# Delta rule in a decoder: odd positions weighed by a product of two gates in one pass, upper levels scaled only where they are read

**Profiler page.** How to read it: one execution, slowest core, us unless ns; L and a number is a source line. 1 busy time by engine, 2 the same in 40 slices (tenths; PEclk the granted TensorE clock), 3 DMA queues, 4 the chain that set the end, 5 groups by cost and what they waited for, 6 DMA issues and landing times. The chain is left out here.

```text
span 385.0 us, 9031 instructions; the slowest of 8 cores (378.2 to 385.0 us)
## 1 busy us (share of the span) xinstructions
PE 306.1 (80%) x3651; PEld 205.8 (53%) x3651; DVE 222.7 (58%) x579; ACT 166.9 (43%) x340; POOL 99.4 (26%) x115
## 2 busy tenths in 40 slices
PE   7999699688856778987761776867989988878994
PEld 5456465245434465454531454646767856544982
DVE  2799540467047624468989499989792533225112
ACT  3435434435354674468861030206516334552342
POOL 3587523064033030002201548523002000001000
PEclk9999969969999999999995568699967999998999
DMA  7500000060000000020000000204121008500000
GB/s 184 105 15 3 2 4 3 11 172 4 1 0 1 2 2 2 0 77 6 1 0 2 0 2 3 31 1 71 20 42 17 3 11 238 190 0 1 2 2 27
DMA packets 35427, 12.09 MB, mean 31 GB/s; under 512 B 23984, under 2 KB 33400, under 8 KB 35386
## 3 DMA queue, kind: packets, MB, share of 16 engines
q1 hardware_dynamic: 35026, 11.24, 12.5%
q10 hardware_dynamic: 360, 0.27, 0.3%
HBM read 10.44 MB, written 1.06 MB: 30 GB/s over the span
## 5 line engine op out<-in xcount | busy, mean ns | idle before, releaser
L50 PE MATMUL psum<-idle 128*128 128x512 bf16 x162 | 47.1, 403 | 3.8 <-PEq L65 1.6
L2073 PE MATMUL psum<-dr_kq,dr_kSq 64*64 64x64 f32 (+1 forms) x640 | 26.6, 245 | 12.3 <-DVE dr_kq L2602 9.4
L2073 PEld LDWEIGHTS psum<-dr_kq,dr_kSq 64*64 64x64 f32 (+1 forms) x640 | 24.3, 152 | 15.7 <-issue 15.4
L50 PEld LDWEIGHTS psum<-idle 128*128 128x128 bf16 x162 | 15.3, 103 | 21.1 <-issue 9.6
L2421 POOL TENSOR_TENSOR dr_kSq<-dr_kSq,dr_decay 128x256 f32<-128x256 f32 x16 | 13.9, 883 | 28.2 <-PE psum L2073 28.2
L1596 DVE SCALAR_TENSOR_TENSOR dr_spent<-dr_charge 128x32 f32<-128x32 f32 x63 | 14.0, 223 | 2.1
L1592 DVE SCALAR_TENSOR_TENSOR dr_charge<-dr_spent,dr_charge 128x32 f32<-128x32 f32 x64 | 13.7, 214 | 1.8
L953 POOL TENSOR_TENSOR xattn_exp<-xattn_exp,xattn_row_inv 128x512 f32<-128x512 f32 x8 | 8.2, 1043 | 20.2 <-DVE xattn_row_inv L929 20.2
L2433 POOL TENSOR_TENSOR dr_pairs<-dr_kSq 128x512 f32<-128x512 f32 x4 | 5.0, 1275 | 32.0 <-ACT dr_kSq L2249 32.0
L256 PE MATMUL psum<-attn_k,attn_q 32*64 32x64 f32 x512 | 9.5, 226 | 3.8 <-issue 3.3
L2602 DVE TENSOR_TENSOR dr_kq<-dr_kq,dr_decay 128x512 f32<-128x512 f32 x16 | 12.5, 800 | 0.0
(11 more groups left out here) (429 smaller groups left out, 809.7 us busy)
## 6 DMA issues: line engine op xcount, KB each, us to landing
experts_w<-in_L_ffn_w_dram SPq DMA_DIRECT2D x16, 256.0 KB, 6.7
room<-in_L_attn_Wff_dram SPq DMA_DIRECT2D x3, 256.0 KB, 3.4
systems_dram<-dr_compact SPq DMA_DIRECT2D x2, 136.0 KB, 1.8
dr_system<-systems_dram SPq DMA_DIRECT2D x2, 136.0 KB, 4.1
attn_x_rows<-in_x_dram SPq DMA_DIRECT2D x1, 256.0 KB, 4.1
attn_wq_rows<-in_L_attn_Wq_dram SPq DMA_DIRECT2D x1, 256.0 KB, 5.0
attn_wk_rows<-in_L_attn_Wk_dram SPq DMA_DIRECT2D x1, 256.0 KB, 6.3
attn_wv_rows<-in_L_attn_Wv_dram SPq DMA_DIRECT2D x1, 256.0 KB, 7.4
```

Source lines behind the costliest of these rows:

```text
L50: self.nc.tensor.matmul(out, self.idle[:, :], self.idle[:, :].unsqueeze(1).to_broadcast([P, 512 // P, P]), start=True, stop=True)
L2073: last = nc.tensor.matmul(out[into[j], :, n, :], kS[x][r, n, keys], rhs[r, :, 1, :, :], start=True, stop=True)
```

**Timings so far.**

- time, median of 3 runs: 387.57 us (384.59 to 387.6)
- the profiled execution, slowest of 8 cores: 385.0 us span (cores 378.2 to 385.0)
- TensorE busy: 306.1 us, 80%
- VectorE busy: 222.7 us, 58%
- ScalarE busy: 166.9 us, 43%
- GpSimd busy: 99.4 us, 26%

**Task.**

```python
    def step(carry, ins):
        s, mem = carry
        qt, kt, vt, dt, at, bt = ins
        mem = DECAY * mem + dt
        sg = jax.nn.sigmoid(SBETA * (mem - THR))
        hard = (mem > THR).astype(mem.dtype)
        spike = sg + jax.lax.stop_gradient(hard - sg)
        mem = mem - spike * THR
        alpha = jax.nn.sigmoid(at + asp * spike)
        beta = jax.nn.sigmoid(bt[..., None] + jnp.sum(spike * bsp, -1, keepdims=True))
        active = (jnp.sum(jnp.abs(spike), -1, keepdims=True) > 0).astype(qt.dtype)
        alpha = jnp.where(active > 0, alpha, jnp.ones_like(alpha))
        beta = beta * active
        s = s * alpha[..., None]
        pred = jnp.einsum('bhk,bhkv->bhv', kt, s)
        s = s + (beta * kt)[..., None] * (vt - pred)[:, :, None, :]
        out = jnp.einsum('bhk,bhkv->bhv', qt, s)
        return ((s, mem), out)
```

**Modification.**

`weigh`, which wrote `kq` = keys and queries times alpha at all positions, becomes two passes: even positions times their own gate, and odd positions times the product of the pair's two gates (`blocks[y][1]`, made by GpSimd's `decays(y, 0)`), which includes what the level-0 scaling of `kq` did. The neighbour product reads raw odd keys and queries and even keys already scaled by the odd gate, so it comes behind GpSimd's `scale(y, 0)`. That scaling no longer waits for the neighbour sums. GpSimd leaves the last left block of levels 3 and 4 unscaled, VectorE at level 4 scales only the last 16 positions. The orders on GpSimd and VectorE change with it.

```diff
@@ -2410,15 +2410,24 @@
     def _(pool):
         def scale(x, l):
 
-            pool.wait_ge(level_ready[l], upto(x))
             if l == 0:
                 pool.wait_ge(sq_ready, upto(x))
                 pool.wait_ge(paired, upto(x))
+                pool.wait_ge(even_ready, upto(x))
             else:
+                pool.wait_ge(level_ready[l], upto(x))
                 pool.wait_ge(decays_ready[l - 1], upto(x))
-            total = blocks[x][l][:, :, :].rearrange("p n (c two) -> p (n c) two", two=2)[:, :, 1]
-            ks = half_of(kS[x], l, 0)
-            pool.tensor_tensor(ks, ks, total.unsqueeze(2).to_broadcast([P, HB * (LR >> l), 1 << l]), ALU.mult
+            if l < 3:
+                total = blocks[x][l][:, :, :].rearrange("p n (c two) -> p (n c) two", two=2)[:, :, 1]
+                ks = half_of(kS[x], l, 0)
+                pool.tensor_tensor(ks, ks, total.unsqueeze(2).to_broadcast([P, HB * (LR >> l), 1 << l]), ALU.mult
+                                   ).then_inc(kS_scaled[l], 1)
+                return
+
+            upper = LR // (1 << l) - 1
+            total = blocks[x][l][:, :, :].rearrange("p n (c two) -> p n c two", two=2)[:, :, 0:upper, 1]
+            ks = kS[x].rearrange("p n (c two l) -> p n c two l", two=2, l=1 << l)[:, :, 0:upper, 0, :]
+            pool.tensor_tensor(ks, ks, total.unsqueeze(3).to_broadcast([P, HB, upper, 1 << l]), ALU.mult
                                ).then_inc(kS_scaled[l], 1)
 
         def push_logits(y):
@@ -2442,11 +2451,10 @@
         def multiply_neighbours(y):
 
 
-            pool.wait_ge(kq_ready, upto(y))
-            pool.wait_ge(kSq_ready, upto(y))
+            pool.wait_ge(kS_scaled[0], upto(y))
             if y >= 2:
                 pool.wait_ge(level_ready[0], upto(y) - 2)
-            odd = kq[y][:, :, :].rearrange("p w (m two) -> p w m two", two=2)[:, :, :, 1]
+            odd = kSq[y][:, :, :].rearrange("p w (m two) -> p w m two", two=2)[:, :, :, 1]
             even = kSq[y][:, 0:1, :].rearrange("p w (m two) -> p w m two", two=2)[:, :, :, 0]
             pool.tensor_tensor(products[y % 2][:, :, :], odd, even.to_broadcast([P, 2, HB * T // 2]), ALU.mult
                               ).then_inc(neighbours_ready, 1)
@@ -2459,31 +2467,35 @@
             pair = blocks[x][l][:, :, :].rearrange("p n (c two) -> p (n c) two", two=2)
             pool.tensor_tensor(flat(blocks[x][l + 1]), pair[:, :, 0], pair[:, :, 1], ALU.mult).then_inc(decays_ready[l], 1)
 
-        def all_decays(x):
-            for l in range(LEVELS - 2):
+        def high_decays(x):
+            for l in range(1, LEVELS - 2):
                 decays(x, l)
 
         each((pair_up,), range(NT))
         each((push_logits,), PAIRS[1])
-        each((all_decays,), PAIRS[0])
-
+        decays(0, 0)
         scale(0, 0)
+        high_decays(0)
+        decays(1, 0)
+        scale(1, 0)
+        high_decays(1)
         scale(0, 1)
-        scale(1, 0)
         scale(1, 1)
+        decays(2, 0)
         scale(0, 2)
+        scale(2, 0)
         multiply_neighbours(2)
         scale(1, 2)
+        decays(3, 0)
+        high_decays(2)
+        scale(3, 0)
         multiply_neighbours(3)
-        all_decays(2)
         scale(0, 3)
-        scale(2, 0)
         scale(2, 1)
         scale(1, 3)
         scale(0, 4)
-        scale(3, 0)
         scale(2, 2)
-        all_decays(3)
+        high_decays(3)
         scale(3, 1)
         scale(2, 3)
         scale(1, 4)
@@ -2529,20 +2541,28 @@
             dve.scalar_tensor_tensor(alphas, gate_bank(y), 0.5, alphas, ALU.is_lt, ALU.max
                                      ).then_inc(gates_ready, 1)
 
-        def weigh(y):
+        def weigh_even(y):
             dve.wait_ge(gates_ready, upto(y))
             dve.wait_ge(kSq_ready, upto(y))
-            dve.tensor_tensor(kq[y][:, :, :], kSq[y][:, :, :], flat(alpha[y]).unsqueeze(1).to_broadcast([P, 2, HB * T]), ALU.mult
-                              ).then_inc(kq_ready, 1)
+            every = lambda m: m.rearrange("p w (m two) -> p w m two", two=2)[:, :, :, 0]
+            even = flat(alpha[y]).rearrange("p (m two) -> p m two", two=2)[:, :, 0]
+            dve.tensor_tensor(every(kq[y][:, :, :]), every(kSq[y][:, :, :]), even.unsqueeze(1).to_broadcast([P, 2, HB * LR]),
+                              ALU.mult).then_inc(even_ready, 1)
+
+        def weigh_odd(y):
+
+            dve.wait_ge(decays_ready[0], upto(y))
+            every = lambda m: m.rearrange("p w (m two) -> p w m two", two=2)[:, :, :, 1]
+            dve.tensor_tensor(every(kq[y][:, :, :]), every(kSq[y][:, :, :]),
+                              flat(blocks[y][1]).unsqueeze(1).to_broadcast([P, 2, HB * LR]), ALU.mult).then_inc(scaled[0], 1)
 
         def multiply_neighbours(y):
 
 
-            dve.wait_ge(kq_ready, upto(y))
-            dve.wait_ge(kSq_ready, upto(y))
+            dve.wait_ge(kS_scaled[0], upto(y))
             if y >= 2:
                 dve.wait_ge(level_ready[0], upto(y) - 2)
-            odd = kq[y][:, :, :].rearrange("p w (m two) -> p w m two", two=2)[:, :, :, 1]
+            odd = kSq[y][:, :, :].rearrange("p w (m two) -> p w m two", two=2)[:, :, :, 1]
             even = kSq[y][:, 0:1, :].rearrange("p w (m two) -> p w m two", two=2)[:, :, :, 0]
             dve.tensor_tensor(products[y % 2][:, :, :], odd, even.to_broadcast([P, 2, HB * T // 2]), ALU.mult
                               ).then_inc(neighbours_ready, 1)
@@ -2594,13 +2614,18 @@
         def scale(x, l):
             L = 1 << l
             dve.wait_ge(level_ready[l], upto(x))
-            pair = blocks[x][l][:, :, :].rearrange("p n (c two) -> p (n c) two", two=2)
-            if l > 0:
-                dve.wait_ge(decays_ready[l - 1], upto(x))
-                dve.wait_ge(scaled[l - 1], upto(x))
-            right = kq[x][:, :, :].rearrange("p w (m two l) -> p w m two l", two=2, l=L)[:, :, :, 1, :]
-            dve.tensor_tensor(right, right, pair[:, :, 0].unsqueeze(1).unsqueeze(3).to_broadcast(
-                [P, 2, HB * (LR >> l), L]), ALU.mult).then_inc(scaled[l], 1)
+            dve.wait_ge(decays_ready[l - 1], upto(x))
+            dve.wait_ge(scaled[l - 1], upto(x))
+            if l < TOP:
+                pair = blocks[x][l][:, :, :].rearrange("p n (c two) -> p (n c) two", two=2)
+                right = kq[x][:, :, :].rearrange("p w (m two l) -> p w m two l", two=2, l=L)[:, :, :, 1, :]
+                dve.tensor_tensor(right, right, pair[:, :, 0].unsqueeze(1).unsqueeze(3).to_broadcast(
+                    [P, 2, HB * (LR >> l), L]), ALU.mult).then_inc(scaled[l], 1)
+                return
+
+            right = kq[x][:, :, :].rearrange("p w (n t) -> p w n t", n=HB)[:, :, :, T - L:T]
+            dve.tensor_tensor(right, right, blocks[x][l][:, :, 2].unsqueeze(1).unsqueeze(3).to_broadcast(
+                [P, 2, HB, L]), ALU.mult).then_inc(scaled[l], 1)
 
         def parts(x, l):
             L = 1 << l
@@ -2716,29 +2741,31 @@
         each((spikes, raise_logits), PAIRS[0])
         each((spikes,), PAIRS[1])
         gates(0)
+        weigh_even(0)
         beta_logits(0)
-        weigh(0)
+        gates(1)
+        weigh_odd(0)
+        weigh_even(1)
+        multiply_neighbours(0)
+        weigh_odd(1)
         raise_logits(2)
-        multiply_neighbours(0)
-        gates(1)
-        scale(0, 0)
-        weigh(1)
+        multiply_neighbours(1)
         keep_ct(0, 0)
-        multiply_neighbours(1)
         scale(0, 1)
         raise_logits(3)
-        scale(1, 0)
         keep_ct(1, 0)
         gates(2)
         beta_logits(1)
         keep_ct(0, 1)
         gates(3)
+        weigh_even(2)
         scale(0, 2)
         scale(1, 1)
-        weigh(2)
+        weigh_odd(2)
         keep_ct(0, 2)
         keep_ct(1, 1)
-        weigh(3)
+        weigh_even(3)
+        weigh_odd(3)
         scale(1, 2)
         beta_logits(2)
         denominators(0)
```

More of the change, by code:

```diff
@@ L1825, in delta_rule @@
     (merged, cleared, neighbours_ready, charged, spent_ready, consts, spikes_staged, logits, beta_ready, sig_ready, counted, pushed, raised, paired, gates_ready, kq_logits, kSq_ready,
-     sq_ready, kq_ready, n2_ready, summed, counts_kept, biased, e_ready, logn_ready, norm_ready, length_ready,
+     sq_ready, even_ready, n2_ready, summed, counts_kept, biased, e_ready, logn_ready, norm_ready, length_ready,
      squared, denom_ready, inverted, turned, logq_ready, nq_ready, q2_ready, q_eps_ready, v_ready, v_kept, diag_ready,
@@ L1831, in delta_rule @@
         "merged", "cleared", "neighbours_ready", "charged", "spent_ready", "consts", "spikes_staged", "logits", "beta_ready", "sig_ready", "counted", "pushed", "raised", "paired", "gates_ready",
-        "kq_logits", "kSq_ready", "sq_ready", "kq_ready", "n2_ready", "summed", "counts_kept", "biased", "e_ready",
+        "kq_logits", "kSq_ready", "sq_ready", "even_ready", "n2_ready", "summed", "counts_kept", "biased", "e_ready",
```

**Outcome.** Run time went down by 1.2%.

The changed kernel took 382.65 us (median of 20 runs, 377.16 to 386.21) beside 386.87 us for the kernel before (20 runs, 382.21 to 391.25); the ratio is 0.9878 with a 95% interval of 0.9845 to 0.9911, which is 4.7 us of 387. Runs of the slower state, in which one die has a lower granted clock, count in the medians and are left out of all ratios here.

The account below looks back on a forecast made before the run. VectorE's queue was taken to set the pace in the delta rule until the second systems leave. 4.8 (start) + 1 (less work) - 2 (tile 3 wait) gave about 4 us, so 383.6 us, range 379.5 to 387.6.

Parts of the forecast that it names:

- The start: First neighbour product ahead of the raised logits, level 1 of tile 0 about 4 us earlier; 4.8 us gained at tile 2's gates.
- Less work on VectorE: Full-width weighing (1.66 us a tile) and level-0 scaling (0.8) become two passes of about 0.7: about 1 us a tile.
- The wait for GpSimd at tile 3: Tile 3's odd pass waits for a decay behind a neighbour product and two scalings on GpSimd: VectorE idles some 2 us.
- The savings between the two compactions: Savings between first compaction and first solve (level-0 scalings of tiles 2 and 3, half a level-4 scaling) vanish behind 6.5 us round trip.
- The upper scalings: The narrower upper-level scalings elsewhere fall into idle time, so they gain nothing.
- The way to the other side: GpSimd passes stretch beside VectorE's, tiles 1 and 3 wait 3 us longer each: 389 us; slower by over 1% given 0.07.

**Why the prediction was right, and which of its steps was not.**

Forecast was 383.6 us in a range of 379.5 to 387.6; measured were 382.65 us, and the ratio of 0.9878 is a gain of 4.7 us (3.4 to 6.0) where 4 was forecast.

Marks below are counted from VectorE's gates pass of tile 0, the pass that completes this tile's alpha and starts the levels; each is the median of the eight cores in one profiled execution. A compaction is VectorE's last pass before the systems of two tiles leave for memory.

**The main cause** of the gain is that the first neighbour product reaches TensorE earlier and level 1 follows it at once. VectorE's queue sets the pace up to the last compaction, and this stretch became 4.35 us shorter (56.87 to 52.52 us). With the new passes kept and only the order of four steps on VectorE put back, it took 55.02 us: 2.50 of the 4.35 were gone. The same order alone, in the kernel before, shortened it by 2.40. With the odd passes of two tiles put back behind the neighbour sums and made to wait for them, as the old scalings did, it took 54.09 us, 1.57 more. With 2.2 us of work put back into the even passes it took 54.25 us, 1.73 more. The three overlap (their sum, 5.8, is over 4.35), so each is the price of one in the presence of the others. GpSimd's new order was not put back as a whole in any run.

The stretch reaches the end of the program on the average core. With the order put back, the order alone, the even passes at full width and the whole change, the second solve began 1.72, 2.24, 2.49 and 4.09 us earlier than before, and the mean span of the eight cores was 1.7, 1.6, 2.6 and 5.1 us shorter (each +-0.8 to 1.2). The slowest core, which gives the time, scatters more: with the order alone its ratio to the kernel before was 1.0039 (0.998 to 1.0098), and in four of the seven runs behind that ratio it was a core with a mean granted clock below 0.88.

Step by step:

- *The start.* The forecast put level 1 about 4 us earlier and the gates of tile 2 4.8 us earlier. Measured: 3.78 and 5.05 us. TensorE had idled 2.08 us before the first neighbour sums and 1.57 before level 1, and idles at neither now. Right, with one thing left out: what level 1 waited for last was GpSimd's scaling (221.13 to 222.47), not VectorE's (done at 221.77). Both waited for the neighbour sums, and the change frees both; with only VectorE's put back, level 1 came 0.94 us later.
- *Less work on VectorE.* The forecast took 0.7 us for each new pass and so about 1 us a tile; the groups show 9.9 us before and 7.9 after for four tiles, 0.5 a tile. Beside GpSimd the passes average 0.96 and 1.04 us; 0.7 is their length where nothing disturbs them. The sum of the forecast then counted 1 us for all four tiles together. That term can't be seen by itself: up to the gates of tile 2 it is part of the 5.05, from there to the first compaction nothing is gained, and between the compactions, where it was said to vanish, 1.7 us are.
- *The wait for GpSimd at tile 3.* Forecast: some 2 us lost, as the odd pass waits for a decay that stands late in GpSimd's order. The trace shows 2.35 us, and the stretch from the gates of tile 2 to the first compaction is 2.4 us longer (28.86 - 11.79 = 17.07 against 31.49 - 16.84 = 14.65). With the order alone it stays at 14.64; with the order put back and the new passes kept it is 17.08. So the loss belongs to the new passes. Right in size, but only partly a matter of GpSimd's order: with that decay moved ahead the wait vanished and the stretch took 16.52 us, just 0.55 less, because VectorE's passes then ran beside GpSimd's. The three concerned grew from 2.37 to 4.00 us.
- *The savings between the two compactions.* **This step failed.** The forecast said that the level-0 scalings of tiles 2 and 3, no longer there, would gain nothing, since the way of the first systems through memory took 6.5 us anyway. The stretch between the two compactions went from 25.38 to 23.66 us, 1.7 us less, and with the order alone it stayed at 25.40. The mistake: in the kernel before the first solve began 6.25 us after the compaction *without* an idle time on VectorE, on all eight cores, so it was VectorE's queue that ended that stretch and not the transfer. With less in the queue VectorE came first, on core 0 waited 0.81 us for the DMA, and started 5.51 us after the compaction (median). The 6.5 us had been read from the second systems, whose transfer is another sample. 0.74 of the 1.7 us came there. Most of the rest came in the first solve itself, which took 10.4 us before and 9.4 after (median; 10.4 with the order alone, 9.5 with the order put back and the new passes kept). In the kernel before its first two passes ran beside GpSimd's scalings of tiles 2 and 3 and took 1.23 and 0.65 us on core 7; after the change they took 0.87 and 0.39 on core 0. The forecast has no term for that, and no run isolates it.
- *The upper scalings.* Forecast to fall into idle time. With them at full width the end of the first compaction, the first solve, the end of the last compaction and the second solve moved by +0.05, +0.31, +0.56 and -0.57 us: at most about half a microsecond, not settled.

The sum as it should have been: 5.05 (start) - 2.42 (tile 3) + 1.72 (between the compactions) = 4.35 us at the last compaction, and 4.09 at the second solve. That the forecast's 4.8 + 1 - 2 = 3.8 came within 0.6 us of that is partly luck: it counted 1 us of work that shows nowhere by itself and nothing for the 1.7 us between the compactions, and these two errors cancel for the most part.

The way to the other side that was named, GpSimd's passes stretching beside VectorE's so that tiles 1 and 3 wait 3 us longer each, is there in part: tile 1 waits 0.70 us and tile 3 2.35 us. The Trainium skill, in "SBUF — State Buffer", section "SBUF: two separate sides", says that a VectorE instruction with two SBUF inputs and a GpSimd one that reads SBUF hold a shared port pair exclusively, one after the other. The trace agrees: VectorE's first even pass is recorded from 208.87 for 1.55 us and ends 0.55 us after GpSimd's push did (209.87), where undisturbed passes of this shape take 0.67 to 0.69.

**What to carry to other kernels.**

Before a pass is made narrower, look at what stands ahead of the first one that another engine needs: a step that waits for that same engine, put in front of the product it is to get, cost 2.4 to 2.5 us here, more than 2.2 us of work put back into the passes did (1.7). A saving in front of a transfer's arrival is lost only if the row of the arrival shows idle time; a landing without idle time means that the queue, not the transfer, was last. Taking a wait away between VectorE and GpSimd is worth less than the wait when what follows then runs beside the other engine's passes: 0.5 to 0.6 us of 2.35 here. And where the time is that of the slowest of independent cores, marks counted from a common instruction and the mean over the cores show a change of 2 us that the slowest core hides.

**What was not expected of the hardware.**

Behind the second solve the kernels do the same work, yet from its start to the last correction of the solution (the add of `dr_GT` for tile 3) the cores took from 22.8 to 27.8 us, before and after alike, and the cores that took longer have the lower granted clock of TensorE. Two cores of the same execution of the changed kernel, in windows of 8 us; the columns are the window and its length, busy time of PE, PEld, DVE, ACT and POOL, the granted clock, the DMA share and GB/s. First core 0, then core 5.

```profile
259.40:267.50 8.10, 8.10 (x221) 6.72 (x220) 5.02 (x11) 7.48 (x26) 0.56 (x2) 1.00 0.26 37
267.50:275.50 8.00, 5.22 (x126) 4.33 (x124) 7.04 (x30) 0.71 (x3) 0.42 (x1) 0.85 0.01 3
275.50:283.50 8.00, 8.00 (x122) 6.21 (x118) 7.66 (x20) 1.19 (x2) 0.00 (x0) 0.50 0.36 60
```

```profile
253.00:261.60 8.60, 8.39 (x213) 6.84 (x215) 6.84 (x15) 7.68 (x25) 0.91 (x2) 1.00 0.32 44
261.60:269.60 8.00, 6.45 (x190) 5.32 (x184) 7.07 (x30) 2.58 (x8) 0.41 (x1) 1.00 0.01 4
269.60:277.60 8.00, 7.87 (x154) 5.33 (x154) 7.66 (x20) 3.73 (x11) 0.00 (x0) 1.00 0.44 69
```

What stands ahead of it is TensorE's wait for the corrected `dr_GT` of tile 1, again core 0 and then core 5:

```profile
273.68 1.60 PE L1981 MATMUL psum<-dr_v,dr_GT 32*32 32x64 f32 x26 [2.78 <-DVE dr_GT L2706]
```

```profile
267.84 0.92 PE L1981 MATMUL psum<-dr_v,dr_GT 32*32 32x64 f32 x26 [1.55 <-DVE dr_GT L2706]
```

Core 0 idled 2.78 us there, fell from 2.4 to 1.2 GHz (granted 0.50) and needed 27.3 us for the part; core 5 idled 1.55 us, stayed at 1.00 and needed 22.8 us. In the two traces of before and after, the five cores that idled 0.75 to 1.55 us needed 22.8 to 23.3 us and the eleven that idled 1.81 us or more needed 24.5 to 27.8. The idle time comes from VectorE, which starts the second solve later when the systems arrive later. So in these two traces a transfer that landed 1 us later went with up to 4 us more in the part behind it, as much as the change itself brings, and the slowest core is the one that counts. That the idle time causes it is not shown, and the order doesn't hold strictly: with the order put back one core idled 1.54 us and still needed 27.8, another idled 2.34 us and needed 23.3, and with the decay of tile 3 moved ahead one idled 1.31 us and needed 26.4. Nor does it explain why moving the order alone brought 2.2 us at the second solve and nothing to the slowest core: the part took 25.2 us there in the median of the cores and 25.0 in the kernel before, and the slowest core of that execution lost its time behind it, 94.4 us to the end where six others needed 83.5 or 83.6.
